# One third of the stack transfers issued by ScalarE instead of SyncE, long weight splits in pieces, and new instruction orders, in a four-layer graph network on 8 cores

### Which function is being tuned?

```python
# x: (64, 128, 256) float32, adj: (128, 128) int32, shared by all graphs
def attend(logits):  return softmax(where(adj == 0, -inf, logits))

# layer 0: one-head graph attention
Wh = x @ W
x = layernorm(x + attend(leaky_relu(Wh @ a_src [:, None] + Wh @ a_dst [None, :], 0.2)) @ Wh)
# layer 1: 8 heads of 32 features
q, k, v = heads(x @ Wq.T + bq), heads(x @ Wk.T + bk), heads(x @ Wv.T + bv)
x = layernorm(x + merge(attend(q @ k.T / sqrt(32)) @ v) @ Wo.T + bo)
# layer 2: 4 graph attention heads (256 -> 4 x 256), elu, one more head (1024 -> 256), elu, feed-forward
h = concat(elu(attend(leaky_relu(f1 + f2, 0.01)) @ (x @ W_heads[i])) for i in range(4))
o = elu(attend(leaky_relu(g1 + g2, 0.01)) @ (h @ W_out))
x = layernorm(x + layernorm(relu(o @ w1 + b1) @ w2 + b2 + o) * gamma + beta)
# layer 3: sum over neighbours
x = layernorm(x + deg * (x @ Wi.T + b) + adj @ (x @ Wj.T))
```

### Which lines change?

The transfers of a pair's stack are parted: SyncE issues 8 of the 12 and ScalarE 4, each after the same waits. The splits of Wh and Wout on GpSimd are made in 4 pieces and that of W3 in 2, which stand apart in GpSimd's list. The last normalisation signals each graph of a pair by itself, and SyncE stores each graph by itself. The order lists of all engines are new.

```diff
+PIECES = {n: 1 if n not in ("Wh", "Wout", "W3") else 2 if n == "W3" else 4 for n in SPLIT}
+LOW = {n: sum(PIECES[m] for m in list(SPLIT)[:k + 1]) for k, n in enumerate(SPLIT)}
     "POOL": """
-        W0.0 x0.0 x0.1 g0s.0 Wq.0 Wk.0 g0s.1 x0.2 Wv.0 Wo.0 n0.0 g0s.2 xr.0 x0.3 n0.1 xr.1 g0s.3 Wh.0 n0.2 xr.2 Wout.0 n0.3
+        x0.0 W0.0 x0.1 Wq.0 x0.2 Wk.0 g0s.0 g0s.1 Wv.0 g0s.2 Wo.0 x0.3 n0.0 xr.0 Wh.0 g0s.3 Wh.1 Wh.2 n0.1 n0.2 Wh.3 n0.3
+        Wout.0 Wout.1 xr.1 Wout.2 Wout.3 xr.2 w1.0 w2.0 o0.0 W3.0 o1.0 W3.1 o2.0 xr.3 o3.0 o0.1 n1.0 o1.1 o0.2 x2.0 o1.2 xb.0
...
     "ACT": """
-        W0.0 x0.0 x0.1 wh_0.0 wh_1.0 Wq.0 wh_0.1 g0b.0 Wk.0 wh_1.1 g0c.0 x0.2 pt0.0 Wv.0 g0b.1 Wo.0 g0c.1 wh_0.2 pt0.1 wh_1.2
+        x0.0 W0.0 x0.1 Wq.0 wh_0.0 x0.2 Wk.0 wh_0.1 wh_1.0 wh_1.1 Wv.0 wh_0.2 g0b.0 g0b.1 wh_1.2 g0c.0 pt0.0 g0c.1 Wo.0 g0b.2
+        pt0.1 x0.3 g0c.2 Wh.0 pt0.2 n0b.0 wh_0.3 wh_1.3 x1T.0 Wout.0 q.0 g0b.3 k.0 g0c.3 w1.0 n0b.1 v.0 pt0.3 x1T.1 st.0 n0b.2
+        q.1 x1T.2 e0.0 n0b.3 v.1 w2.0 k.1 p0.0 x1T.3 e1.0 q.2 o0.0 st.1 p1.0 k.2 e2.0 o1.0 W3.0 v.2 p2.0 e0.1 q.3 e3.0 o2.0
+        p0.1 k.3 p3.0 st.2 v.3 o3.0 e1.1 o0.1 st.3 oT.0 e0.2 e2.1 p1.1 e1.2 p0.2 o1.1 e0.3 n1b.0 p1.2 o0.2 e3.1 p2.1 x2.0 x2T.0
...
     "PE": """
-        wh_0.0 wh_1.0 wh_0.1 g0a.0 wh_1.1 pt0.0 g0a.1 av0.0 wh_0.2 pt0.1 wh_1.2 av0.1 g0a.2 x1T.0 q.0 k.0 wh_0.3 wh_1.3 pt0.2
+        wh_0.0 wh_0.1 wh_1.0 wh_1.1 wh_0.2 g0a.0 wh_1.2 g0a.1 pt0.0 g0a.2 av0.0 pt0.1 av0.1 pt0.2 wh_0.3 wh_1.3 x1T.0 av0.2
+        g0a.3 q.0 k.0 v.0 pt0.3 x1T.1 av0.3 q.1 s0.0 x1T.2 s1.0 v.1 k.1 p0.0 x1T.3 q.2 k.2 o0.0 s2.0 p1.0 v.2 o1.0 p2.0 s0.1
...
+        def stack_ready(engine, g):
+
+            for name in ("q_hi", "q_lo", "k_hi", "k_lo"):
+                engine.wait_ge(S[name], g.all)
+            engine.wait_ge(S["W_lo"], LOW[("Wo", "Wh", "W3", "Wout")[g.i]])
+            if g.i in (1, 3):
+                engine.wait_ge(S["prep"], PREP.index("Wa" if g.i == 1 else "Wout_a") + 1)
+
+            engine.wait_ge(S["v_ps"], g.all)
+            engine.wait_ge(S["xr"], g.all)
+
+        def stack_block(g, j, r):
+
+            which = (slice(0, 3, 2), slice(1, 3), slice(0, 4, 3))[j]
+            return f(g.stacks[DH * j:DH * (j + 1), r:r + QS + 1:QS]), f(g.kq[DH * r:DH * (r + 1), which])
...
             def stack(g):
...
-                for j, which in enumerate((slice(0, 3, 2), slice(1, 3), slice(0, 4, 3))):
+                stack_ready(sp, g)
+                for j in (0, 1):
                     for r in range(R):
-                        sp.dma_start(f(g.stacks[DH * j:DH * (j + 1), r:r + QS + 1:QS]), f(g.kq[DH * r:DH * (r + 1), which])) \
-                          .then_inc(S[f"stack{g.i}"], 16)
+                        sp.dma_start(*stack_block(g, j, r)).then_inc(S[f"stack{g.i}"], 16)

             def store(g):
-                sp.wait_ge(S["x4"], g.all)
-                sp.dma_start(out_v[g.i], g.xo[:]).then_inc(S["out"], 16)
+                for b in range(G):
+                    sp.wait_ge(S["x4"], g(b + 1, G))
+                    sp.dma_start(out_v[g.i][:, b], g.xo[:, b]).then_inc(S["out"], 16)
...
                     hi, lo, src = main(name)
+                    if PIECES[name] > 1:
+                        size = hi.shape[1] // PIECES[name]
+                        hi, lo, src = (t[:, g.i * size:(g.i + 1) * size] for t in (hi, lo, src))
                     nc.gpsimd.tensor_tensor(lo, src, f(hi), ALU.subtract).then_inc(S["W_lo"], 1)
...
                         last = nc.scalar.activation(rows_[:, b], rows_[:, b], ACT.Identity, scale=g.rs[:, k, b:b + 1], bias=g.off[:, k, b:b + 1])
-                    last.then_inc(S[name], 1)
+                        if k == 4 or b == G - 1:
+                            last.then_inc(S[name], 1)
...
+            def stack(g):
+
+                stack_ready(act, g)
+                for r in range(R):
+                    nc.scalar.dma_start(*stack_block(g, 2, r)).then_inc(S[f"stack{g.i}"], 16)
...
                 if g.first and name in SPLIT:
-                    pe.wait_ge(S["W_lo"], list(SPLIT).index(name) + 1)
+                    pe.wait_ge(S["W_lo"], LOW[name])
```

More of the change, by code:

```diff
@@ L56 @@
     "POOL": """
-        W0.0 x0.0 x0.1 g0s.0 Wq.0 Wk.0 g0s.1 x0.2 Wv.0 Wo.0 n0.0 g0s.2 xr.0 x0.3 n0.1 xr.1 g0s.3 Wh.0 n0.2 xr.2 Wout.0 n0.3
-        w1.0 o0.0 w2.0 W3.0 o1.0 o2.0 xr.3 o0.1 o3.0 o1.1 n1.0 o0.2 o2.1 o1.2 o3.1 x2.0 n1.1 o0.3 xb.0 o2.2 x2.1 xb.1 o3.2
-        g2c0.0 o1.3 g2c1.0 g2c0.1 n1.2 o2.3 g2c1.1 o3.3 hh0.0 hh1.0 n1.3 hh2.0 hh3.0 x2.2 hh0.1 xb.2 hh1.1 g2c0.2 g2c1.2 hh2.1
-        g3s.0 hh3.1 g2c0.3 g2c1.3 g3s.1 x2.3 xb.3 o3T.0 hh0.2 f1h.0 hh1.2 o3T.1 hh0.3 hh2.2 hh3.2 hh1.3 n2.0 f1h.1 hh2.3 hh3.3
@@ L61 @@
-        g3s.2 n3.0 n2.1 n3.1 g3s.3 x3T.0 o3T.2 f1h.2 x3T.1 o3T.3 n2.2 f1h.3 n3.2 x3T.2 n2.3 n3.3 n4.0 x3T.3 n4.1 n4.2 n4.3""",
-    "ACT": """
-        W0.0 x0.0 x0.1 wh_0.0 wh_1.0 Wq.0 wh_0.1 g0b.0 Wk.0 wh_1.1 g0c.0 x0.2 pt0.0 Wv.0 g0b.1 Wo.0 g0c.1 wh_0.2 pt0.1 wh_1.2
[L64 to L74, removed]
@@ L75 @@
-    "DVE": """
[L76 to L88, removed]
@@ L89 @@
-    "PE": """
-        wh_0.0 wh_1.0 wh_0.1 g0a.0 wh_1.1 pt0.0 g0a.1 av0.0 wh_0.2 pt0.1 wh_1.2 av0.1 g0a.2 x1T.0 q.0 k.0 wh_0.3 wh_1.3 pt0.2
[L91 to L99, removed]
+        x0.0 W0.0 x0.1 Wq.0 x0.2 Wk.0 g0s.0 g0s.1 Wv.0 g0s.2 Wo.0 x0.3 n0.0 xr.0 Wh.0 g0s.3 Wh.1 Wh.2 n0.1 n0.2 Wh.3 n0.3
@@ new lines @@
+        Wout.0 Wout.1 xr.1 Wout.2 Wout.3 xr.2 w1.0 w2.0 o0.0 W3.0 o1.0 W3.1 o2.0 xr.3 o3.0 o0.1 n1.0 o1.1 o0.2 x2.0 o1.2 xb.0
+        o2.1 o0.3 o3.1 o2.2 g2c0.0 o3.2 n1.1 o1.3 g2c1.0 x2.1 xb.1 n1.2 g2c0.1 o2.3 g2c1.1 o3.3 hh0.0 hh1.0 hh2.0 x2.2 hh3.0
+        xb.2 n1.3 g2c0.2 g2c1.2 hh0.1 g3s.0 hh1.1 hh2.1 hh3.1 g2c0.3 g2c1.3 x2.3 xb.3 g3s.1 hh0.2 o3T.0 hh1.2 o3T.1 f1h.0 hh2.2
+        hh3.2 hh0.3 hh1.3 f1h.1 n2.0 hh2.3 hh3.3 g3s.2 n3.0 g3s.3 n2.1 o3T.2 f1h.2 n3.1 o3T.3 x3T.0 n2.2 f1h.3 n3.2 x3T.1 n2.3
@@ new lines @@
+        n3.3 x3T.2 x3T.3 n4.0 n4.1 n4.2 n4.3""",
+    "ACT": """
+        x0.0 W0.0 x0.1 Wq.0 wh_0.0 x0.2 Wk.0 wh_0.1 wh_1.0 wh_1.1 Wv.0 wh_0.2 g0b.0 g0b.1 wh_1.2 g0c.0 pt0.0 g0c.1 Wo.0 g0b.2
+        pt0.1 x0.3 g0c.2 Wh.0 pt0.2 n0b.0 wh_0.3 wh_1.3 x1T.0 Wout.0 q.0 g0b.3 k.0 g0c.3 w1.0 n0b.1 v.0 pt0.3 x1T.1 st.0 n0b.2
+        q.1 x1T.2 e0.0 n0b.3 v.1 w2.0 k.1 p0.0 x1T.3 e1.0 q.2 o0.0 st.1 p1.0 k.2 e2.0 o1.0 W3.0 v.2 p2.0 e0.1 q.3 e3.0 o2.0
+        p0.1 k.3 p3.0 st.2 v.3 o3.0 e1.1 o0.1 st.3 oT.0 e0.2 e2.1 p1.1 e1.2 p0.2 o1.1 e0.3 n1b.0 p1.2 o0.2 e3.1 p2.1 x2.0 x2T.0
+        p0.3 o1.2 e1.3 p3.1 o2.1 er.0 e2.2 o0.3 p1.3 o3.1 p2.2 e3.2 oT.1 g2b0.0 g2b1.0 o2.2 p3.2 g2c0.0 o3.2 g2c1.0 o1.3 g2d0.0
+        oT.2 n1b.1 x2.1 x2T.1 g2d1.0 e2.3 er.1 gx0.0 p2.3 e3.3 n1b.2 g2b0.1 gx1.0 g2c0.1 g2b1.1 o2.3 p3.3 x2T.2 g2c1.1 hT0.0
+        o3.3 er.2 g2d0.1 g2d1.1 hT1.0 hh0.0 oT.3 gx0.1 hT2.0 hh1.0 x2.2 hh2.0 gx1.1 hT3.0 g2b0.2 g2b1.2 hh3.0 g2c0.2 hT0.1
+        g2c1.2 hh0.1 n1b.3 hT1.1 wh3_0.0 g2d0.2 x2T.3 hT2.1 hh1.1 wh3_1.0 er.3 g2d1.2 hT3.1 hh2.1 gx0.2 hh3.1 g2b0.3 g3b.0
+        gx1.2 g3c.0 g2c0.3 g2b1.3 wh3_0.1 g2c1.3 x2.3 hT0.2 pt3.0 hT1.2 wh3_1.1 g2d0.3 g2d1.3 hh0.2 g3b.1 av3.0 g3c.1 hT2.2
+        pt3.1 gx0.3 hh1.2 o3T.0 av3.1 gx1.3 hT3.2 o3T.1 f1.0 f1h.0 hh2.2 hT0.3 hh3.2 hh0.3 hT1.3 f1.1 f1h.1 hh1.3 hT2.3 hT3.3
+        wh3_0.2 hh2.3 hh3.3 wh3_1.2 g3b.2 g3c.2 pt3.2 n3b.0 wh3_0.3 av3.2 wh3_1.3 o3T.2 x3T.0 g3b.3 g3c.3 f1.2 pt3.3 f1h.2
+        av3.3 mm0.0 o3T.3 n3b.1 f1.3 f1h.3 mm1.0 x3T.1 n3b.2 x3T.2 mm0.1 mm1.1 n3b.3 mm0.2 x3T.3 mm1.2 mm0.3 mm1.3 n4b.0 n4b.1
+        n4b.2 n4b.3""",
@@ new lines @@
+    "DVE": """
+        masks.0 W0a.0 adj.0 adjo.0 wh_0.0 wh_0.1 wh_1.0 wh_1.1 wh_0.2 g0b.0 wh_1.2 g0b.1 g0c.0 pt0.0 av0.0 g0c.1 g0b.2 pt0.1
+        n0.0 g0c.2 av0.1 pt0.2 Pa0.0 wh_0.3 wh_1.3 x1T.0 av0.2 n0.1 n0.2 q.0 g0b.3 k.0 g0c.3 Pa1.0 v.0 pt0.3 x1T.1 Pa2.0 av0.3
+        Pa3.0 n0.3 q.1 s0.0 Po0.0 x1T.2 v.1 s1.0 e0.0 k.1 p0.0 x1T.3 o0.0 q.2 e1.0 s2.0 p1.0 k.2 Po1.0 o1.0 e2.0 s0.1 p2.0 s3.0
+        v.2 e0.1 Po2.0 q.3 o2.0 e3.0 p0.1 k.3 p3.0 s1.1 Po3.0 v.3 o3.0 e1.1 o0.1 s0.2 s2.1 oT.0 b3.0 s1.2 e0.2 wo.0 e2.1 p1.1
+        n1.0 s0.3 e1.2 o1.1 p0.2 s3.1 e0.3 p1.2 o0.2 s1.3 e3.1 p2.1 x2T.0 p0.3 o1.2 s2.2 e1.3 p3.1 o2.1 s3.2 o0.3 er.0 o3.1
+        p1.3 e2.2 p2.2 e3.2 oT.1 g2b0.0 o2.2 p3.2 g2b1.0 g2c0.0 wo.1 o3.2 n1.1 g2c1.0 o1.3 oT.2 g2d0.0 s2.3 x2T.1 g2d1.0 wo.2
+        n1.2 e2.3 s3.3 er.1 gx0.0 p2.3 e3.3 g2b0.1 gx1.0 g2c0.1 g2b1.1 o2.3 p3.3 x2T.2 g2c1.1 hT0.0 o3.3 er.2 g2d0.1 g2d1.1
+        hT1.0 gx0.1 hT2.0 oT.3 gx1.1 hT3.0 g2b0.2 wo.3 g2b1.2 g2c0.2 n1.3 hT0.1 g2c1.2 wh3_0.0 hT1.1 g2d0.2 x2T.3 wh3_1.0
+        g2d1.2 hT2.1 er.3 hT3.1 gx0.2 g3b.0 g2b0.3 gx1.2 g2c0.3 g2b1.3 g3c.0 wh3_0.1 g2c1.3 pt3.0 hT0.2 wh3_1.1 hT1.2 g2d0.3
+        g2d1.3 g3b.1 av3.0 hT2.2 g3c.1 pt3.1 gx0.3 o3T.0 av3.1 gx1.3 hT3.2 o3T.1 hT0.3 hT1.3 f2.0 n2.0 hT2.3 n2b.0 hT3.3
+        wh3_0.2 wh3_1.2 g3b.2 n3.0 g3c.2 f2.1 pt3.2 n2.1 wh3_0.3 av3.2 wh3_1.3 o3T.2 g3b.3 x3T.0 g3c.3 pt3.3 n2b.1 n3.1 av3.3
```

(17 more changed lines are left out.)

### Where does the old version spend its time?

How to read it: one execution, slowest core, us unless ns; L and a number is a source line. 1 busy time by engine, 2 the same in 40 slices (tenths; PEclk the granted TensorE clock), 3 DMA queues, 4 the chain that set the end, 5 groups by cost and what they waited for, 6 DMA issues and landing times.

```text
span 234.5 us, 4229 instructions; the slowest of 8 cores (230.3 to 234.5 us)
## 1 busy us (share of the span) xinstructions
PE 196.0 (84%) x1383; PEld 179.5 (77%) x1392; DVE 168.1 (72%) x475; ACT 172.6 (74%) x505; POOL 118.7 (51%) x170
## 2 busy tenths in 40 slices
PE   0277887688799998999989999999999997877750
PEld 0267786677699897989788999989999995756540
DVE  3534899999976798867858744477658686698971
ACT  3149596879666879999999998989998547633462
POOL 5229669397403124392424669262478834465632
PEclk9999999999659999999999999999999999999997
DMA  5999934646380640000000000000000000000013
GB/s 155 261 327 334 314 136 112 157 102 153 84 202 5 158 114 3 0 0 4 0 1 3 0 0 3 0 0 4 0 3 0 0 3 0 1 1 3 0 45 134
DMA packets 8486, 16.53 MB, mean 70 GB/s; under 512 B 1296, under 2 KB 3600, under 8 KB 7952
## 3 DMA queue, kind: packets, MB, share of 16 engines
q1 hardware_dynamic: 8464, 16.26, 25.1%
HBM read 8.92 MB, written 1.05 MB: 42 GB/s over the span
## 4 chain that ended last, share of the span: by engine, by line
PE 60%; ACT 16%; DVE 9%; DMA 5%; SPq 4%; issue 3%; POOL 2%; ACTq 0%; POOLq 0%; DVEq 0%
PE ps L272 15%; PE ps L274 14%; PE ps L273 14%; ACT sm L612 4%; DMA xn<-in_x_n 4%; SPq L350 3%; PE ps L1122 3%; PE ps L1208 2%; ACT m L553 2%; PE ps L1234 2%; ACT pT_hi L529 2%; PE ps L1235 2%; PE ps L1219 2%; PE ps L1145 1%; DVE scrap L759 1%
## 5 line engine op out<-in xcount | busy, mean ns | idle before, releaser
L475 POOL TENSOR_TENSOR hT_lo<-he,hT_hi 128x512 fp32r<-128x512 f32 x16 | 20.7, 1306 | 11.8 <-ACT hT_hi L682 11.8
L612 ACT ACTIVATE sm<-ps,s1neg 128x128 f32<-128x128 f32 x64 | 23.0, 397 | 0.4 <-DVE s1neg L927 0.4
L272 PE MATMUL ps<-hT_lo,w_hi 128*128 128x256 f32 x64 | 18.4, 287 | 0.6 <-DVE hT_lo L855 0.6
L272 PE MATMUL ps<-w_lo,hT_hi 128*128 128x258 f32 x64 | 18.4, 288 | 0.0
L407 POOL TENSOR_TENSOR n_ve<-n_mv,eps_t 128x2 f32<-128x2 f32 x20 | 4.6, 230 | 27.3 <-DVE n_mv L874 27.3
L274 PE MATMUL ps<-w_hi,hT_hi 128*128 128x258 f32 x64 | 18.1, 283 | 0.0
L273 PE MATMUL ps<-w_hi,hT_lo 128*128 128x258 f32 x64 | 18.1, 282 | 0.0
L274 PE MATMUL ps<-hT_hi,w_hi 128*128 128x256 f32 x64 | 17.9, 280 | 0.0
L273 PE MATMUL ps<-hT_hi,w_lo 128*128 128x256 f32 x64 | 17.8, 279 | 0.0
L272 PE MATMUL ps<-w_lo,xT_hi 128*128 128x258 f32 x16 | 6.7, 421 | 11.9 <-POOL xT_lo L420 11.9
L449 POOL TENSOR_TENSOR onat<-onat,s1rec 128x128 f32<-128x128 f32 x16 | 6.5, 403 | 19.2 <-DVE s1rec L936 9.9
(11 more groups left out here) (240 smaller groups left out, 854.0 us busy)
## 6 DMA issues: line engine op xcount, KB each, us to landing
stacks<-kq SPq DMA_DIRECT2D x48, 128.0 KB, 2.4
xt<-in_x_t SPq DMA_DIRECT2D x4, 256.0 KB, 7.0
xn<-in_x_n SPq DMA_DIRECT2D x4, 256.0 KB, 10.0
raw_Wqkvo<-in_weights SPq DMA_DIRECT2D x1, 1024.0 KB, 11.0
att_h<-in_att_rows SPq DMA_DIRECT2D x2, 512.0 KB, 11.5
raw_Wh<-in_weights SPq DMA_DIRECT2D x1, 1024.0 KB, 15.7
raw_Wout<-in_weights SPq DMA_DIRECT2D x1, 1024.0 KB, 18.4
raw_W<-in_weights SPq DMA_DIRECT2D x1, 1024.0 KB, 19.4
```

Of the source, the lines that this page charges most:

```text
L272: nc.tensor.matmul(dst, a[0], b[1], start=start, stop=False)
L475: nc.gpsimd.tensor_tensor(g.hT[1][:, h], g.he[:, h % 2].rearrange("p (c n) -> p c n", c=C), f(g.hT[0][:, h]), ALU.subtract).then_inc(S["h_ ...
L612: last = nc.scalar.activation(g.sm[:, r], g.bank(u % 2, slice(r * P, (r + 1) * P)), ACT.Exp, bias=g.s1neg[:, u % 2, r:r + 1], accum_out=g. ...
```

### How long did it take before?

| | before |
|---|---|
| time, median of 3 runs | 237.44 us (236.64 to 238.05) |
| time of the profiled execution | 236.29 us |
| its span on the slowest core (6) | 234.5 us |
| spans of all cores | 230.3 to 234.5 us |
| granted TensorE clock, mean of a core | 0.963 to 0.977 |
| TensorE busy (PE) | 196.0 us, 84% |
| ScalarE busy (ACT) | 172.6 us, 74% |
| VectorE busy (DVE) | 168.1 us, 72% |
| GpSimd busy (POOL) | 118.7 us, 51% |

### Faster or slower?

Slower: a run takes 6.7% more time than it did.

The changed kernel takes 253.2 us (median, 252.28 to 254.46) against 237.4 us before: a ratio of 1.067, with a 95% interval of 1.061 to 1.073.

A forecast was written before the change was run, and what follows sets the result against it. In the first 80 us TensorE was taken as held by stage-to-stage waits and its own clock. Terms -3 - 1.5 + 1 + 0.6 gave about -3 us: 234.4 us, range 230.5 to 238.5 us.

The forecast's parts named there:

- the orders only at the start and at ScalarE's issues: Costs set against the gains: 1 us from ScalarE's in-order issues reaching the end, 0.6 us from the later first matmul.
- the one dip in the trace before: Clock dip of about 10 us in the first 80 us: its going counted 3 us, at even chances 1.5 us.
- The stack 2.4 us earlier: Stack transfers: 8 on SyncE issue in 4.8 us instead of 7.2, so a stack lands about 2.4 us earlier.
- some 3 us that were to vanish: TensorE's two direct waits for stack transfers, 1.7 and 1.4 us, both removed by the earlier stack: some 3 us gained.
- ScalarE's issuing, priced at 1 us: ScalarE's 4 transfers a pair take 2.4 us each time, 9.6 us in all; 1 us reaches the end.
- strongest way to the other side: Layer 1: blocked ScalarE delays exponentials 2.4 us a pair, another clock dip follows, about 240 us; slower overall had chance 0.20.
- The start: W0's split after the first x puts GpSimd's part before the first matmul: about 1.2 us later, half swallowed by gaps.
- Pieces and stores, priced at nothing: Weight pieces let short GpSimd work pass, two smaller stores replace one at the tail: nothing counted for either.

### Why was the prediction wrong?

The prediction was 234.4 us, 3 us faster, with a range up to 238.5 us; the kernel takes 253.2 us, 6.7% slower.

**Main cause: the new order of the instruction lists in layers 0 and 1.** With SyncE issuing every transfer, the kernel with the new lists takes 254.8 us (1.080 of the kernel before), and with only the order of layers 0 and 1 put back, up to the second unit of the last pair's attention, 238.4 us (1.011): the order costs 16.4 us. With the old order throughout, and the weight pieces and split stores of the change, it takes 233.7 us. No single move explains it: the old beginning alone brought nothing by the ratio to the kernel before (1.069 against 1.067), pair 1's projections moved ahead nothing (1.080 against 1.067), the old order up to pair 1's k some 4 us. In-order lists pass a delay on, and the last input to arrive sets when a stack begins. On one core (core 0) the stack of pair 1 was released by the low part of pair 1's k on VectorE, in the changed kernel (first line) as in the kernel before (second line):

```profile
57.65 0.84 DVE L937 SCALAR_TENSOR_TENSOR kq<-ps,colsb,kq 128x256 fp32r<-128x256 f32 x2
...
47.46 0.87 DVE L914 SCALAR_TENSOR_TENSOR kq<-ps,colsb,kq 128x256 fp32r<-128x256 f32 x2
```

In TensorE's new list pair 1's v and k stand behind pair 0's first scores, and these waited 3.46 us for the first stack:

```profile
48.76 1.31 PE L1231 MATMUL ps<-stacks 96*128 96x128 f32 x4 [3.46 <-DMA stacks<-kq]
```

A second input came late as well, but was not the last: pair 1's residual waits on GpSimd behind the last pair's norm, which waits 7.46 us for VectorE, and behind two pieces of Wout; it is done at 54.2 us, some 4 us ahead of that k (it starts at 52.8 us, and at 35.3 us before):

```profile
49.10 0.20 POOL L423 TENSOR_TENSOR n_ve<-n_mv,eps_t 128x2 f32<-128x2 f32 x1 [7.46 <-DVE n_mv L897]
...
50.31 2.50 POOL L416 TENSOR_TENSOR w_lo<-raw_Wout,w_hi 128x512 fp32r<-128x512 f32 x2
52.77 1.46 POOL L456 TENSOR_TENSOR xr<-xn,rowsb 128x512 f32<-128x512 f32 x1
```

Moving v, k and the residual of pair 1 ahead did not help (255.7 us): on one core the low part of its q, late on VectorE too, then held TensorE for 2.7 us ahead of them.

Over the eight cores the stack of pair 1 begins at 59.9 us in place of 46.8 (median). The prediction priced the orders only at the start and at ScalarE's issues, 1.6 us against 16.4 (and another 4.7 us for the order behind layer 1). That is the step that failed.

**The clock.** The prediction gave the one dip in the trace before an even chance to go. Instead TensorE, fed late, ran dry more often, and its clock fell after several such stretches: it passed 27.3 us at half clock ahead of the last score against 10.2 us (median core). That this costs time and does not only mark waiting was tested: 36 dummy matmuls inside waits for stacks took the kernel with all transfers on SyncE from 254.8 to 250.6 us, with half clock cut from 34.1 to 18.8 us. As the dummies only add work, I put these 4 us down to the clock; the rest of the dips was left. The Trainium skill, "TensorE: Matmul & The Clock Gate", section "What's actually happening", says that the throttled state is the default and that activity releases it; these runs agree as to the activity, with a granted clock of 0.50 after TensorE was busy 2.06 of 4 us, and 1.00 where the dummies kept it busy 7.73 of 8 us.

**The stack 2.4 us earlier.** This term was read from the issuing time alone, 4 of 12 issues at 0.6 us. But the DMA engines were busy 0.86 to 0.94 of the time while SyncE issued alone. From first issue to landing the first stack took 9.6 us before, 9.1 us after the change, and 8.7 us with the parting alone in the old lists (medians of the eight cores): a gain of 0.5 us where it counted, not 2.4. TensorE's waits for stacks, some 3 us that were to vanish, did vanish on all cores with the parting alone, and that kernel was slower all the same; in the changed kernel they went up, from 2.7 to 5.3 us (medians). That the new list puts the first scores ahead of work that covered the transfers before is the likely reason, read from the list and from the 3.46 us above, and not tested by itself. The busy share stood in a row that the prediction itself used, at 0.91, and was not read. The Trainium skill, "DMA: Bandwidth & Descriptors", section "Issuing engines are not separate DMA queues", says that transfers of all issuing engines run on the same 16 DMA engines, and that issuing from several saves only the time it takes to initiate them; these durations agree.

**ScalarE's issuing, priced at 1 us.** Mis-sized: alone, in the old lists and at places where ScalarE had gaps, the parting made the kernel 2.7% slower (2.0% to 3.4%), 242.0 us, 5 to 6 us, net of the faster stacks. A batch of four held ScalarE for 2.9 us there (median of the eight cores), not far from the 2.4 us that the prediction counted; the share of it that reaches the end was put too low. In the new lists giving it back brought nothing (254.8 us against 253.2 us), so its cost does not add to that of the order; TensorE's waits for stacks rose from 5.3 to 9.5 us instead. The prediction's strongest way to the other side, ScalarE blocked and another dip, named a real mechanism, but at about 240 us it was only the smaller part.

**The start.** The step held for the first matmul: it moved from 10.2 to 11.3 us (1.2 expected), and the old beginning brought it back. The end did not move with it.

**Pieces and stores, priced at nothing.** With the old lists they make the kernel 1.4% faster (0.4% to 2.3%), 233.7 us; the last score came at 100.1 us in place of 102.8, and half clock fell from 10.2 to 5.1 us. Which of the two gains wasn't told apart by a run; that the gain stands ahead of the last score speaks for the pieces, which is an argument and not a test.

Open: which of the moves within layers 0 and 1 carries how much. The first stack, 6.6 us late in the changed kernel, stayed at 41.0 us with the old beginning and came back to 35.7 us with the old order up to pair 1's k, so its delay arises between the two. Each partial return of the old order changed the waits and dips behind it, so shares were not told apart.

### What carries over to other kernels?

A change that brings new in-order lists is priced by its lists: look for items of an early chain that stand behind items that wait, and price the clock with the waits. Before issuing from a second queue, look at the busy share of the DMA engines during the issues: here it was 0.89, and a second issuer brought the landing of a stack forward by 0.9 of 9.6 us at best, while an engine that issues in its own list stands still. When a change has several parts, run each on the old order: here the pieces and stores alone gain 1.4%, while the whole loses 6.7%.

### What did the runs show of the hardware that was not expected?

VectorE can stand still for as long as a GpSimd instruction runs beside it. A reduction of 128x256 from two SBUF operands takes 0.42 us, but took 2.60 us beside a GpSimd subtraction of 2.36 us, in the kernel before:

```profile
58.13 0.42 DVE L759 CUSTOM_DVE_ANT_0 scrap<-raw_Wout,att_out 128x256 f32<-128x256 f32 x1
58.44 2.36 POOL L400 TENSOR_TENSOR w_lo<-raw_W,w_hi 128x1024 fp32r<-128x1024 f32 x1 [1.29 <-ACT w_hi L523]
58.48 2.60 DVE L759 CUSTOM_DVE_ANT_0 scrap<-raw_Wout,att_out 128x256 f32<-128x256 f32 x1
```

With the same weight in two pieces, in the old lists, where the first piece took 1.28 us, it took 1.52 us:

```profile
56.00 2.69 POOL L415 TENSOR_TENSOR w_lo<-raw_W,w_hi 128x512 fp32r<-128x512 f32 x2 [1.30 <-ACT w_hi L538]
56.03 1.52 DVE L781 CUSTOM_DVE_ANT_0 scrap<-raw_Wout,att_out 128x256 f32<-128x256 f32 x1
```

The Trainium skill, "SBUF — State Buffer", section "SBUF: two separate sides", says that a VectorE instruction with two SBUF inputs and a GpSimd instruction that reads SBUF share a pair of ports, which the one that starts first holds for its whole instruction; the rows agree, and a shorter GpSimd instruction makes a shorter stop.

The other surprise was that 36 matmuls whose result nobody reads made a kernel 4 us faster (254.8 to 250.6 us), as told above.
